# The three passes of each split product regrouped over its operands, each group behind its own wait

### What is the reference?

```python
qh = (h @ wq + bq).reshape(b, q_len, 16, 128)
kh = (ctx @ wk + bk).reshape(b, t, 16, 128)      # plus one bias_k row
vh = (ctx @ wv + bv).reshape(b, t, 16, 128)      # plus one bias_v row
weights = softmax(einsum('bqhk,bthk->bhqt', qh, kh) / sqrt(128))
x = x + einsum('bhqt,bthk->bqhk', weights, vh).reshape(b, q_len, 2048) @ wo + bo
```

### Which lines change?

Each product list is now built first, and the three passes run as groups over the whole list: all products hi by hi behind the waits for the two `hi` parts, then a second group, then a third, each behind the wait for the `lo` part that it reads. The order by step is: queries, wq_hi hT_hi, then wq_lo, then hT_lo; keys, ctxT_hi wk_hi, then ctxT_lo, then wk_lo; values, ctxT_hi wv_hi, then ctxT_lo (no wait), then wv_lo; outputs, cTs_hi wo_hi, then wo_lo, then cTs_lo; fc2, hi by hi, then the weight's lo, then the gelu's lo. In a grain of queries or keys the two halves of a PSUM bank take turns within each group, and only the first matmul of the grain carries `start`. The number of matmuls, their shapes and their operands stay the same.

```diff
--- before.py
+++ after.py
@@ -272,10 +272,14 @@
             src, loaded, count = raw_slot(("k", 0) if kind == "first" else (kind, n))
             return half_of(src, n) if kind == "first" else src, loaded, count
 
-        def passes(pe, out_ap, w, m, first=True, last=True):
-
-            for n, (a, b) in enumerate(((0, 0), (0, 1), (1, 0))):
-                mm = pe.matmul(out_ap, w[a], m[b], start=first and n == 0, stop=last and n == 2)
+        def hi_wait(piece):
+
+            return split_hi, HI.index(piece) + 1
+
+        def one_pass(pe, products, a, b, first, last):
+
+            for n, (out_ap, w, m) in enumerate(products):
+                mm = pe.matmul(out_ap, w[a], m[b], start=first and n == 0, stop=last, skip_group_check=True)
             return mm
 
         def head(n, h):
@@ -414,31 +418,41 @@
 
                         k2, j2 = GRAINS[g - 2]
                         pe.wait_ge(evac[k2], j2 + 1)
-                    if kind == "k" and n == 0:
-                        pe.wait_ge(*lo_count(("first", half)))
-                    elif half == 0:
-                        pe.wait_ge(*lo_count((kind, n)))
-                    if kind == "q" and j % (2 * NHG) == 0:
-
-                        pe.wait_ge(hT_ready, B * (n // NHG + 1))
-                    if kind != "q":
-                        pe.wait_ge(ctxT_lo, 1)
+                    piece = ("first", half) if (kind, n) == ("k", 0) else (kind, n)
+                    bank_ps = bank_of(grain)
                     if kind == "v":
-
-                        for c in range(C):
-                            w = [t[:, c, half * P:(half + 1) * P] for t in ctxT]
-                            m = [t[:, c * GC:(c + 1) * GC] for t in part(kind, n)]
-                            mm = passes(pe, bank_of(grain)[:, :], w, m, c == 0, c == C - 1)
+                        products = [(bank_ps[:, :], [t[:, c, half * P:(half + 1) * P] for t in ctxT],
+                                     [t[:, c * GC:(c + 1) * GC] for t in part(kind, n)]) for c in range(C)]
                     else:
-
-                        src = ctxT if kind == "k" else hT
+                        src = hT if kind == "q" else ctxT
+                        products = []
                         for i in range(2):
                             h0 = (2 * half + i) * K
                             for c in range(C):
-                                w = [t[:, c * GC + h0:c * GC + h0 + K] for t in part(kind, n)]
-                                m = [t[:, c, :] for t in src]
-                                mm = passes(pe, bank_of(grain)[:, i * R:(i + 1) * R], w, m, c == 0, c == C - 1)
-                    mm.then_inc(done[kind], 1)
+                                products.append((bank_ps[:, i * R:(i + 1) * R],
+                                                 [t[:, c * GC + h0:c * GC + h0 + K] for t in part(kind, n)],
+                                                 [t[:, c, :] for t in src]))
+
+                    pe.wait_ge(*hi_wait(piece))
+                    if kind == "q":
+                        pe.wait_ge(ln_hi, B * (n // NHG + 1))
+                        one_pass(pe, products, 0, 0, True, False)
+                        pe.wait_ge(*lo_count(piece))
+                        one_pass(pe, products, 1, 0, False, False)
+                        pe.wait_ge(hT_ready, B * (n // NHG + 1))
+                        one_pass(pe, products, 0, 1, False, True).then_inc(done["q"], 1)
+                    elif kind == "k":
+                        pe.wait_ge(ctxT_hi, 1)
+                        one_pass(pe, products, 0, 0, True, False)
+                        pe.wait_ge(ctxT_lo, 1)
+                        one_pass(pe, products, 0, 1, False, False)
+                        pe.wait_ge(*lo_count(piece))
+                        one_pass(pe, products, 1, 0, False, True).then_inc(done["k"], 1)
+                    else:
+                        one_pass(pe, products, 0, 0, True, False)
+                        one_pass(pe, products, 1, 0, False, False)
+                        pe.wait_ge(*lo_count(piece))
+                        one_pass(pe, products, 0, 1, False, True).then_inc(done["v"], 1)
 
                 for step, *at in steps("tensor"):
                     if step == "warm":
@@ -555,13 +569,15 @@
                         u, = at
                         l, hg, b = unit_of(u)
                         n = l * NHG + hg
+                        products = [(out_ps[b][:, 0:D], [t[:, u % 2, h * P:(h + 1) * P] for t in cTs],
+                                     [t[:, h * D:(h + 1) * D] for t in part("o", n)]) for h in range(HG)]
+                        pe.wait_ge(cT_hi, u + 1)
+                        pe.wait_ge(*hi_wait(("o", n)))
+                        one_pass(pe, products, 0, 0, hg == 0, False)
                         pe.wait_ge(*lo_count(("o", n)))
+                        one_pass(pe, products, 0, 1, False, False)
                         pe.wait_ge(cT_split, u + 1)
-                        for h in range(HG):
-                            w = [t[:, u % 2, h * P:(h + 1) * P] for t in cTs]
-                            m = [t[:, h * D:(h + 1) * D] for t in part("o", n)]
-                            mm = passes(pe, out_ps[b][:, 0:D], w, m, hg == 0 and h == 0, hg == NHG - 1 and h == HG - 1)
-                        mm.then_inc(out_done, 1)
+                        one_pass(pe, products, 1, 0, False, hg == NHG - 1).then_inc(out_done, 1)
                     if step == "fc1":
 
                         b, i = at
@@ -581,14 +597,18 @@
                         mm.then_inc(fc1_done, 1)
                     if step == "fc2":
                         b, i, t = at
-                        pe.wait_ge(*lo_count(("v", SETS + i)))
-                        pe.wait_ge(g_split, gelu_count(b, i, t))
+                        products = []
                         for j in range(t * GS, (t + 1) * GS):
                             f = i * (FC // 2) + j
-                            w = [g[:, b, f * P:(f + 1) * P] for g in gs]
-                            m = [g[:, j * D:(j + 1) * D] for g in part("v", SETS + i)]
-                            mm = passes(pe, out_ps[b][:, 0:D], w, m, f == 0, f == FC - 1)
-                        mm.then_inc(fc2_done, 1)
+                            products.append((out_ps[b][:, 0:D], [g[:, b, f * P:(f + 1) * P] for g in gs],
+                                             [g[:, j * D:(j + 1) * D] for g in part("v", SETS + i)]))
+                        pe.wait_ge(g_hi, gelu_count(b, i, t))
+                        pe.wait_ge(*hi_wait(("v", SETS + i)))
+                        one_pass(pe, products, 0, 0, (i, t) == (0, 0), False)
+                        pe.wait_ge(*lo_count(("v", SETS + i)))
+                        one_pass(pe, products, 0, 1, False, False)
+                        pe.wait_ge(g_split, gelu_count(b, i, t))
+                        one_pass(pe, products, 1, 0, False, (i, t) == (1, 1)).then_inc(fc2_done, 1)
 
             @block.scalar
             def _(act):
```

### What did one profiled run look like?

The page is one execution under the profiler, slowest core; times in us unless marked ns, Lnnn a source line. Parts: engine busy times, 40 slices in busy tenths (PEclk is TensorE's granted clock), DMA queues, the critical chain, the costliest instruction groups (busy, mean ns, idle before and its releaser), DMA issues.

```text
span 161.6 us, 3243 instructions; the slowest of 8 cores (158.9 to 161.6 us)
## 1 busy us (share of the span) xinstructions
PE 153.0 (95%) x1166; PEld 142.6 (88%) x1166; DVE 101.0 (63%) x199; ACT 96.5 (60%) x250; POOL 85.5 (53%) x70
## 2 busy tenths in 40 slices
PE   7867999999999989999999999999999999999993
PEld 2456798989999888999989999999889999989993
DVE  0137877655566588998367635385673588666891
ACT  3159859349458946974661742787269648532640
POOL 1009494555945982226469995661079534045510
PEclk9999999999999999999999999999999999999999
DMA  3798599930699209549925234748000001500001
GB/s 105 207 334 305 127 283 168 351 108 2 61 262 347 119 0 290 233 114 193 296 116 218 61 113 130 239 129 352 2 4 0 4 0 37 223 4 2 0 0 65
DMA packets 7647, 22.63 MB, mean 140 GB/s; under 512 B 960, under 2 KB 1984, under 8 KB 7504
## 3 DMA queue, kind: packets, MB, share of 16 engines
q1 hardware_dynamic: 7488, 22.43, 45.4%
q10 hardware_dynamic: 144, 0.00, 0.0%
HBM read 22.15 MB, written 0.28 MB: 139 GB/s over the span
## 4 chain that ended last, share of the span: by engine, by line
PE 71%; POOL 9%; ACT 5%; DVE 5%; DMA 4%; issue 3%; SPq 1%; DVEq 0%; POOLq 0%
PE bank L278 47%; PE bank L526 7%; PE bank L550 7%; DMA x<-x_in 4%; PE bank L579 4%; PE bank L537 4%; POOL wv_lo L290 3%; POOL prob L399 2%; POOL wo_lo L290 1%; POOL wk_lo L290 1%; ACT qT L632 1%; ACT wk_hi L610 1%; PE bank L508 1%; DVE cTs_lo L821 1%; POOL x L395 1%
## 5 line engine op out<-in xcount | busy, mean ns | idle before, releaser
L399 POOL TENSOR_TENSOR prob<-prob,rinv 128x512 f32<-128x512 f32 x16 | 19.8, 1236 | 32.1 <-DVE rinv L805 32.1
L667 ACT ACTIVATE prob<-bank,nmax 128x129 f32<-128x129 f32 x64 | 22.7, 375 | 13.2 <-DVE nmax L798 12.0
L290 POOL TENSOR_TENSOR wv_lo<-raw,wv_hi 128x1024 fp32r<-128x1024 f32 x9 | 21.6, 2398 | 11.5 <-ACT wv_hi L610 11.4
L278 PE MATMUL bank<-ctxT_hi,wk_hi 128*128 128x256 f32 x64 | 18.7, 292 | 1.0 <-DVE ctxT_lo L705 1.0
L278 PE MATMUL bank<-wo_hi,cTs_hi 128*128 128x256 f32 x64 | 18.6, 291 | 0.9 <-POOL wo_lo L290 0.5
L278 PE MATMUL bank<-hT_hi,wq_hi 128*128 128x256 f32 x64 | 18.4, 287 | 0.4 <-DVE hT_lo L771 0.4
L790 DVE TENSOR_TENSOR qT<-bank,params 128x512 f32<-128x512 f32 x16 | 11.0, 690 | 11.1 <-PE bank L278 6.5
L278 PE MATMUL bank<-ctxT_lo,wk_hi 128*128 128x256 f32 x64 | 17.9, 280 | 0.0
L278 PE MATMUL bank<-hT_lo,wq_hi 128*128 128x256 f32 x64 | 17.9, 279 | 0.0
L278 PE MATMUL bank<-wo_hi,cTs_lo 128*128 128x256 f32 x64 | 17.9, 279 | 0.0
L278 PE MATMUL bank<-hT_hi,wq_lo 128*128 128x256 f32 x64 | 17.9, 279 | 0.0
(11 more groups left out here) (104 smaller groups left out, 422.8 us busy)
## 6 DMA issues: line engine op xcount, KB each, us to landing
raw<-w_all SPq DMA_DIRECT2D x34, 512.0 KB, 6.5
bv_less_bias_v_rows<-bv_less_bias_v_dram SPq DMA_DIRECT2D x8, 256.0 KB, 7.3
v<-fc_in SPq DMA_DIRECT2D x1, 1024.0 KB, 4.9
bo_rows<-bo_all SPq DMA_DIRECT2D x1, 384.0 KB, 11.0
cin<-ctx_in SPq DMA_DIRECT2D x1, 256.0 KB, 3.0
x<-x_in SPq DMA_DIRECT2D x1, 256.0 KB, 7.3
out<-x SPq DMA_DIRECT2D x2, 128.0 KB, 1.7
l0w_sb<-l0w SPq DMA_DIRECT2D x1, 145.5 KB, 2.8
```

The costliest lines, as they stand in the source:

```text
L278: mm = pe.matmul(out_ap, w[a], m[b], start=first and n == 0, stop=last and n == 2)
L290: eng.tensor_tensor(w_lo, src, w_hi.bitcast(f32), ALU.subtract).then_inc(lo_count((kind, n))[0], 1)
L399: pool.tensor_tensor(prob[:, u % 2, :, 0:P], prob[:, u % 2, :, 0:P], rinv[:, u % 2, :].unsqueeze(2).to_broadcast([P, HG, P]), ALU.mult).th ...
L667: last = act.activation(prob[:, u % 2, h, :], score_ps[half][:, j * TS:(j + 1) * TS], ACT.Exp, bias=nmax[:, u % 2, half, j:j + 1], accum_o ...
```

### How long did it take before?

| what | value |
|---|---|
| time before, median of 2 runs | 162.76 us (161.72 to 163.81) |
| the profiled execution's own time | 163.35 us |
| its span, slowest core (core 7) | 161.6 us |
| spans of the eight cores | 158.9 to 161.6 us |
| granted TensorE clock, by core | 0.987 to 1.000 |
| TensorE matmul busy | 153.0 us (95%), 1166 matmuls |
| VectorE, ScalarE, GpSimd busy | 101.0, 96.5, 85.5 us |
| chain of work that ended last: TensorE | 71% |
| of that, the matmuls of split products (L278) | 47% of the span |
| read from HBM | 22.15 MB, 139 GB/s |

### What did the forecast say?

The prediction took TensorE to bound the kernel from about 26 us on; waits on low parts worth 0.4, 0.5 and 0.4 to 0.6 us summed to 1.3 to 1.5 us, so 162.76 less 1.4 gave 161.4 us, range 159.8 to 163.2 us.

### Did it help?

Faster: a run takes 0.57% less time than it did.

The kernel after took 161.97 us (median of 38 runs, 160.57 upwards) against 162.79 us for the kernel before (37 runs): ratio 0.9943, 95% interval 0.9923 to 0.9963. Of 162.8 us that is 0.93 us, 0.60 to 1.25 us. The forecast was 1.4 us.

The account below looks back on a forecast made before the run.

Parts of the forecast that it names:

- The kernel is bound by TensorE, and no matmul goes: From about 26 us on, TensorE's matmuls follow without a gap except at a few waits; the change removes no matmul.
- the wait for the low part of the normalized input: At the first queries, hT_hi is there 0.44 us before hT_lo, in the chain: claimed gain 0.4 us.
- the wait for wo_lo: At the first outputs, the 0.5 us wait can be filled with four hi by hi matmuls: claimed gain 0.5 us.
- The wait for cTs_lo: Before 142.53 us TensorE waits 0.4 us for it; with the transposes' wait for VectorE soon after, counted 0.4 to 0.6 us.
- The wait before the first keys: A 1.0 us wait, followed by one for ScalarE's layer-0 work, ending about 18.7 us regardless: worth 0.
- The new waits inside the groups: Two per 72 groups, priced at nothing; rival: 0.05 us at 144 places adds 7 us, 168.5 us; slower by over 2%: 0.07.

Follow-up runs that it names:

- run 1166: Not a follow-up run: "run" is a verb here, and 1166 is the number of matmuls in both the kernel before and the kernel after.

### Why was the prediction right in its direction and too high by half?

The kernel became 0.93 us faster (161.97 against 162.79 us, ratio 0.9943, interval 0.9923 to 0.9963), and 1.4 us had been forecast, just outside what the measurement allows (0.60 to 1.25 us). The main cause of the measured gain is that TensorE starts work on the high parts while low parts are still being made: it reaches the first queries 0.46 us sooner on every core, and is no longer held at the first outputs by the low part of their weights (wo_lo). With everything regrouped but the keys, this took 0.58 us off the mean span of a core. A second cause, smaller in that mean, is that the filled gap before the first keys keeps TensorE's clock at 2.4 GHz: with the keys alone regrouped the mean span fell by 0.28 us. The time of the slowest core needs both. With all but the keys regrouped it did not move (ratio 1.0012, 0.9975 to 1.0049), and the slowest core was one with a cut clock in 10 of 11 executions. A kernel with only regrouped queries, regrouped outputs and four useless warm-up matmuls for the clock had the ratio 0.9907 (0.9875 to 0.9940), no less of a gain than the whole change.

- *The kernel is bound by TensorE, and no matmul goes.* Right. Both kernels run 1166 matmuls, and from layer norm 1 to layer norm 2 both need 53.9 us.
- *At the first queries the wait for the low part of the normalized input is worth 0.4 us.* Right: the stretch before them took 3.80 to 3.87 us, and 3.35 to 3.41 us after. But with the queries alone regrouped the slowest core's time did not move (ratio 0.9996, 0.9957 to 1.0035), while the mean span of a core fell by 0.46 us. On some cores the lead was lost again at the first outputs.
- *At the first outputs the wait for wo_lo is worth 0.5 us.* The mechanism is right, the size only for some cores. I had read the wait of 0.5 us on core 7, the slowest; in the same execution none of the other seven waited for wo_lo. Over four kernels with the old order of outputs TensorE waited for it on 15 of 32 cores, 0.2 to 0.5 us each; over four with the new order on none. The stretch from the first queries to layer norm 1 took 62.82 us in the mean of the eight cores before and 62.66 us after.
- *The wait for cTs_lo, the low part of the attention result, at an outputs step before the last layer norm is worth 0.4 to 0.6 us.* Wrong, and this is the step that makes the forecast too high. It measured 0.04 us, and 0.05 us was lost again behind it. The wait of 0.4 us moved from the outputs to the transposes behind them, which need xn, the normalized x. VectorE makes xn only after the low part for the last outputs, and stood idle for 0.52 us before that, waiting for ScalarE. With xn moved one step ahead in VectorE's list, the stretch became 0.58 us shorter (53.31 in place of 53.89 us). I had seen that the transposes wait for VectorE's chain "soon after", and should have followed it: in the kernel before (core 7) xn was ready at 143.93 us, and the transposes started at 144.03 us, so 0.1 us was the most that could be won there.
- *The wait before the first keys is worth 0.* Right for the reason given, that ScalarE's layer-0 work ends behind it anyway: with the keys alone regrouped they start 1.1 us sooner, and the transposes of layer norm 0 come no sooner (10.7 us after the last layer-0 scores with either order, on cores at full clock). Wrong in the sum, since the gap has a second price, the clock, which the prediction left out. Before, 105 of 256 cores had a cut clock; in the profiled execution the cut lay in layer 0, and such a core took 0.8 to 1.0 us longer for this stretch. With the keys alone regrouped 1 of 96 cores had a cut, with four useless matmuls in the gap 2 of 96, all executions counted, and the mean span fell by 0.28 and 0.31 us. With everything regrouped but the keys the cut came back on 45 of 88 cores. So these two misses pull against each other: 0.4 to 0.6 us was counted that did not come, and some 0.3 us came that was not counted.
- *The new waits inside the groups cost nothing.* Right. There are 128 of them and not 144, as the 16 grains of values have only one each; had each cost 0.05 us, 6.4 us would have been lost. The stretch from layer norm 1 to layer norm 2, full of them, is 0.04 us shorter, and the kernel did not become slower at all.

What stays open: the gains in the mean span are clear by their standard errors of 0.04 to 0.1 us, but no part alone moved the time of the slowest core beyond its interval of 0.4%, so how the 0.93 us divides in that metric was not settled. The regrouped outputs never ran alone, and their share rests on the waits for wo_lo in the traces. Whether regrouped values and fc2 bring anything of their own was not shown either; nothing was missing without them.

### What carries over to other kernels?

Where a wait asks for several operands, start with the products that need only the early ones, but price each such place by the next wait behind it: if the next step hangs on another engine's list, follow that list back to the same moment, and move the one step there too. Read a wait on several cores before it is counted; one that hangs on a load's landing is there on some cores and not on others. A gap that stands in no chain can still cost through TensorE's clock, so look at the granted clock of every core and not of the slowest alone.

### What did the runs show of the hardware?

- In the kernel before, about four cores in ten (105 of 256) showed a cut clock. In its profiled execution TensorE's clock fell to 1.2 GHz for 3.4 us on four cores, from a time between 11 and 13 us on, though the engine had worked since 1.2 us with no gap longer than 1.2 us (core 0: 0.37 and 1.07 us). Core 7, with gaps of 1.82, 0.37 and 0.98 us, was not cut, so the length of the gaps alone does not tell. With the last of these gaps filled by useless matmuls 94 cores of 96 showed no cut.
- At the low level the key matmuls of 256 columns followed each other every 0.21 us (core 0 before, at 13 us), at the high level every 0.12 us. Yet the 3.4 us of it lengthened the stretch from the last layer-0 scores to layer norm 0 by no more than 0.8 to 1.0 us (11.59 to 11.74 against 10.75 us); on a core at full clock TensorE waits for ScalarE and VectorE in it.
- A semaphore wait that is already satisfied has no price that can be seen between matmuls, even in the middle of an accumulation: the stretch from layer norm 1 to layer norm 2 took 53.94 us without them and 53.89 us with them.
